# Eight-layer transformer kernel: other order of the first DMA issues, FP4 rounding without the exponent mask, evictions ahead of quantisation, barrier signal ahead of query issues

## The diff under test

SyncE's first issues come in another order: identity, the first tile of `x` (the other three of its slice in a load of their own), the gates, the transposed context, the six small weights of layer 1, the last seven gate segments, and the up weights behind the next slice of `x` and the masks. ScalarE issues the context rows and then six gate segments. VectorE's pass that masks the exponent is gone: ScalarE writes |y| times 2^22 as bf16 straight from y, and two equal steps of VectorE (maximum, subtract) round by it. In the first stage ScalarE runs the setup evictions of a step before its quantisation. SyncE signals the two barriers ahead of the first two query stackings and waits for the others after them.

```diff
@@ -40,7 +40,7 @@
 GT = T // G
 RING = 4
 MAGIC_INT = 1.5 * 2.0 ** 23
-MAGIC_E2M1 = 1.5 * 2.0 ** 22
+BINADE_E2M1 = 2.0 ** 22
 NUDGE = 1.0 - 2.0 ** -24
 
 
...
@@ -252,6 +251,15 @@
             nstage[name] = nstage.get(name, 0) + 1
             eng.wait_ge(stage_done, NENG * nstage[name])
 
+        def leave_stage(eng, name):
+
+            eng.drain().then_inc(stage_done, 1)
+            nstage[name] = nstage.get(name, 0) + 1
+
+        def enter_stage(eng, name):
+
+            eng.wait_ge(stage_done, NENG * nstage[name])
+
         waits_taken = sem("waits_taken")
 
         w_hi_done = sem("w_hi_done")
@@ -429,7 +437,7 @@
         sg = carve(work, at, (2, FI // 2))
         QW = D + FI
         yq = [carve(work, at, (QW,)) for _ in range(2)]
-        mq = carve(work, at, (QW,))
+        mq = carve(work, at, (QW,)).bitcast(BF16)[:, 0:QW]
         xhq = [carve(work, at, (D + FP,)) for _ in range(2)]
         hqT = carve(work, at, (FP // P, P))
         qsc = [carve(work, at, (64,)) for _ in range(2)]
@@ -511,6 +519,7 @@
         aux = [at[0] - 11 * D]
         raw_d = carve(work, at, (2, FP))
         wm = carve(work, at, (4 * D,))
+        wm_half = wm.bitcast(BF16)
         centred = wm[0:SK, 0:B * D].rearrange("p (b d) -> p b d", b=B)
         wsc = carve(work, at, (64,))
         winv = carve(work, at, (64,))
@@ -777,6 +786,10 @@
             link(dve, dve.tensor_scalar(sc, sc, 1.0 / 6.0, 1e-12, ALU.mult, ALU.max))
             link(dve, dve.reciprocal(inv, sc))
 
+        def round_step(dve, y, m):
+
+            return dve.scalar_tensor_tensor(y, m, BINADE_E2M1 + 2.0, y, ALU.max, ALU.subtract)
+
         FP4_PIECES = ((0, 4), (4, 8), (8, 11))
 
         def fp4_piece(n):
@@ -794,7 +807,7 @@
             y, cols = fp4_piece(n)
             nb = cols // QB
             y3 = y.rearrange("p (a b) -> p a b", b=QB)
-            sc, inv, m = wsc[:, 0:nb], winv[:, 0:nb], wm[:, 0:cols]
+            sc, inv, m = wsc[:, 0:nb], winv[:, 0:nb], wm_half[:, 0:cols]
             if stage == 0:
                 if n == 0:
                     dve.wait_ge(ld["fp4_gate"], 16 * GU_SEGMENTS)
@@ -806,21 +819,19 @@
                     link(dve, dve.memset(raw_d[:, 1, FI:FP], 0.0))
                 fp4_scale(dve, y, sc, inv)
             if stage == 1:
-                link(dve, dve.scalar_tensor_tensor(y3, y3, NUDGE, inv[:, :, None].to_broadcast([P, nb, QB]),
-                                                   ALU.mult, ALU.mult))
-                dve.tensor_scalar(m.bitcast(I32), y.bitcast(I32), 0x7F800000, None,
-                                  ALU.bitwise_and).then_inc(s["m_ready"], 1)
+                dve.scalar_tensor_tensor(y3, y3, NUDGE, inv[:, :, None].to_broadcast([P, nb, QB]),
+                                         ALU.mult, ALU.mult).then_inc(s["m_ready"], 1)
             if stage == 2:
                 dve.wait_ge(s["r_ready"], n + 1)
-                link(dve, dve.scalar_tensor_tensor(y, m, MAGIC_E2M1, y, ALU.add, ALU.add))
-                link(dve, dve.scalar_tensor_tensor(y, y, MAGIC_E2M1, m, ALU.subtract, ALU.subtract))
+                for _ in range(2):
+                    link(dve, round_step(dve, y, m))
             if stage == 3:
                 dve.tensor_tensor(y3, y3, sc[:, :, None].to_broadcast([P, nb, QB]), ALU.mult).then_inc(s["ready"], 1)
 
         def quantise_scalar(act, n):
-            m = wm[:, 0:fp4_piece(n)[1]]
+            y, cols = fp4_piece(n)
             act.wait_ge(q_s["m_ready"], n + 1)
-            act.activation(m, m, ACT.Relu, bias=minus_magic[:], scale=MAGIC_E2M1).then_inc(q_s["r_ready"], 1)
+            act.activation(wm_half[:, 0:cols], y, ACT.Abs, scale=BINADE_E2M1).then_inc(q_s["r_ready"], 1)
 
         def turn_gate_up(pe, dst, n, k):
             a, z = FP4_PIECES[n]
@@ -859,12 +870,13 @@
 
         GU_SEGMENTS = len(gate_up_segments()) // 2
 
-        def load_gate_up(eng, which, done):
-            for a, z in gate_up_segments():
-                if a // FI == which:
-                    src, q = fp4_in[which], a - which * FI
-                    eng.dma_start(raw_gu[a % P:a % P + z - a, a // P, :],
-                                  src[q % FR:q % FR + z - a, q // FR, :]).then_inc(done, 16)
+        ACT_SEGMENTS = 6
+
+        def load_gate_up(eng, which, done, first=0, last=None):
+            for a, z in [c for c in gate_up_segments() if c[0] // FI == which][first:last]:
+                src, q = fp4_in[which], a - which * FI
+                eng.dma_start(raw_gu[a % P:a % P + z - a, a // P, :],
+                              src[q % FR:q % FR + z - a, q // FR, :]).then_inc(done, 16)
 
         def bias_vector(dve):
             dve.wait_ge(q_s["tables"], 3)
...
@@ -1129,7 +1143,8 @@
                 if t == 12:
                     act.wait_ge(ld["bias"], 16)
                     act.copy(brow[:], braw).then_inc(q_s["tables"], 1)
-            load_gate_up(act, 0, ld["fp4_gate"])
+            act.dma_start(ctx1[:], ctx_r).then_inc(ld["ctx"], 16)
+            load_gate_up(act, 0, ld["fp4_gate"], last=ACT_SEGMENTS)
             act.wait_ge(ld["gate"], 16)
             act.activation(tg[:], small[:, 16:25], ACT.Tanh).then_inc(q_s["tables"], 1)
             for t in range(-2, T + 1):
@@ -1148,10 +1163,10 @@
                     act.wait_ge(s["s_read"], t + 1)
                     act.activation(pr0[p], bank[p][:, 0:SK], ACT.Exp, bias=small[:, p:p + 1],
                                    scale=rstd[:, slot:slot + 1]).then_inc(s["exp_done"], 1)
+                setup_units(t)
                 for part in part_steps(t):
                     if part % 4 == 1:
                         quantise_scalar(act, part // 4)
-                setup_units(t)
             for kt in range(0, FP // P, 2):
                 unit(take_down, kt)
             end_stage(act, "act")
@@ -1178,8 +1193,10 @@
                     dve.tensor_tensor(small[:, p:p + 1], small[:, 3:4], rstd[:, slot:slot + 1],
                                       ALU.mult).then_inc(s["s_read"], 1)
                 if has(t + 1):
-                    if (t + 1) % 4 == 0:
+                    if (t + 1) % 4 == 0 and t > -1:
                         dve.wait_ge(ld[f"x{(t + 1) // 4}"], 16)
+                    if t == 0:
+                        dve.wait_ge(ld["x0"], 16)
                     ln_stats(dve, t + 1, (t + 1) % GT, s)
                 parts = part_steps(t)
                 for part in parts[0:1]:
...
@@ -1901,8 +1918,8 @@
                 if has(t) or has(t + 3):
                     act.wait_ge(s["m_ready"], t + 4)
                     for a, z in offset_parts(t):
-                        act.activation(mq[:, a:z], mq[:, a:z], ACT.Relu, bias=minus_magic[:],
-                                       scale=MAGIC_E2M1).then_inc(s["r_ready"], 1)
+                        act.activation(mq[:, a:z], yq[p][:, a:z], ACT.Abs,
+                                       scale=BINADE_E2M1).then_inc(s["r_ready"], 1)
                 if has(t + 1):
                     wait(act, s["h_done"], t + 1)
                     act.wait_ge(s["gu_ready"], 2 * t + 3)
@@ -1960,14 +1977,12 @@
                 if has(t) or has(t + 3):
                     a, z = 0 if has(t + 3) else D, QW if has(t) else D
                     n = (z - a) // QB
-                    y, m = yq[p][:, a:z], mq[:, a:z]
+                    y = yq[p][:, a:z]
                     sc, inv = qsc[p][:, a // QB:z // QB], qinv[:, a // QB:z // QB]
                     y3 = y.rearrange("p (a b) -> p a b", b=QB)
                     fp4_scale(dve, y, sc, inv)
-                    link(dve, dve.scalar_tensor_tensor(y3, y3, NUDGE, inv[:, :, None].to_broadcast([P, n, QB]),
-                                                       ALU.mult, ALU.mult))
-                    dve.tensor_scalar(m.bitcast(I32), y.bitcast(I32), 0x7F800000, None,
-                                      ALU.bitwise_and).then_inc(s["m_ready"], 1)
+                    dve.scalar_tensor_tensor(y3, y3, NUDGE, inv[:, :, None].to_broadcast([P, n, QB]),
+                                             ALU.mult, ALU.mult).then_inc(s["m_ready"], 1)
                 if isinstance(t, int) and T - 3 <= t < T - 1:
                     ln_stats(dve, t - T + 3, t - T + 3, a_s[1])
                 if isinstance(t, int) and T - 2 <= t < T:
@@ -1984,8 +1999,8 @@
                     for b, e in offset_parts(t):
                         yb, mb = yq[p][:, b:e], mq[:, b:e]
                         dve.wait_ge(s["r_ready"], offsets.up())
-                        link(dve, dve.scalar_tensor_tensor(yb, mb, MAGIC_E2M1, yb, ALU.add, ALU.add))
-                        link(dve, dve.scalar_tensor_tensor(yb, yb, MAGIC_E2M1, mb, ALU.subtract, ALU.subtract))
+                        for _ in range(2):
+                            link(dve, round_step(dve, yb, mb))
                     wait(dve, s["tr_copied"], tr.n)
                     dve.tensor_tensor(xhq[p][:, a:z].rearrange("p (a b) -> p a b", b=QB), y3,
```

(29 more changed lines are left out.)

## The program it belongs to

```python
def fp4_quant_dequant(x):                       # blocks of 16
    scale = jnp.maximum(jnp.max(jnp.abs(xb), axis=-1, keepdims=True) / 6.0, 1e-12)
    xn = xb / scale
    idx = jnp.searchsorted(_MID, jnp.abs(xn))   # grid 0, .5, 1, 1.5, 2, 3, 4, 6
    return (_GRID[idx] * jnp.sign(xn) * scale).reshape(shape)

def fp4_linear(x, w):
    return jnp.einsum('bsk,nk->bsn', fp4_quant_dequant(x), fp4_quant_dequant(w))

def _L0_ffn_ref(x, w_gate, w_up, w_down):
    h = jax.nn.silu(fp4_linear(x, w_gate)) * fp4_linear(x, w_up)
    return fp4_linear(h, w_down)

x = x + tanh(g_xattn[0]) * _L0_xattn_ref(_layernorm(x), ctx_1024)
x = x + tanh(g_ffn[0])   * _L0_ffn_ref(_layernorm(x), ...)
...   # pairs 1, 2 and 3
```

## Where the time went without the edit

| | before |
|---|---|
| time, median of 3 runs | 1078.95 us (1070.32 to 1083.32) |
| profiled execution, its own time | 1082.48 us |
| its span | 1080.7 us |
| TensorE (PE) busy, share of the span | 1019.8 us, 94% |
| VectorE (DVE) busy | 769.9 us, 71% |
| ScalarE (ACT) busy | 547.4 us, 51% |
| granted TensorE clock, mean | 0.97 |
| the chain that ended last | PE 83%, DVE 7%, ACT 4%, SPq 2%, DMA 1% |
| PE busy tenths, slices 1 to 6 of 40 (27 us each) | 5 7 8 7 8 9 |
| DMA busy tenths, GB/s, slices 1 and 2 | 9 and 5, 278 and 133 |

### One profiled run, no edit

One profiled execution on the slowest core, in us unless ns is written; L12 is line 12 of the kernel. 1 busy time (PEld: TensorE's weight loads), 2 busy tenths in 40 slices (PEclk: granted clock), 3 DMA queues, 4 the chain that ended last, 5 costly groups with the idle time before them and its releaser, 6 DMA issues.

```text
span 1080.7 us, 19308 instructions
## 1 busy us (share of the span) xinstructions
PE 1019.8 (94%) x6248; PEld 879.3 (81%) x6248; DVE 769.9 (71%) x1744; ACT 547.4 (51%) x1488; POOL 193.7 (18%) x271
## 2 busy tenths in 40 slices
PE   5787899999999999989999979999999999999998
PEld 4666577777899888878999968999678888888887
DVE  5786989997888655478888855888474665655554
ACT  3577555533555565567766733666433234234222
POOL 3332211100110232253111100133240010000000
PEclk9898999999999999999999995999899999999999
DMA  9501010001412000000000012444131221221120
GB/s 278 133 10 43 1 13 1 8 12 30 137 59 64 25 13 1 1 2 1 1 0 0 2 29 61 118 116 122 40 99 54 62 82 41 69 78 60 60 77 30
DMA packets 50516, 54.87 MB, mean 51 GB/s; under 512 B 19411, under 2 KB 37661, under 8 KB 49674
## 3 DMA queue, kind: packets, MB, share of 16 engines
q1 hardware_dynamic: 49573, 53.25, 17.0%
q10 hardware_dynamic: 873, 0.72, 0.3%
HBM read 37.84 MB, written 2.58 MB: 37 GB/s over the span
## 4 chain that ended last, share of the span: by engine, by line
PE 83%; DVE 7%; ACT 4%; SPq 2%; DMA 1%; issue 1%; POOL 0%; PEldq 0%; ACTq 0%; DVEq 0%; PEld 0%
PE psum L2319 17%; PE psum L2330 9%; PE psum L395 6%; PE psum L1828 6%; PE psum L1366 6%; PE psum L1589 5%; PE psum L1565 4%; PE psum L2105 4%; PE psum L2121 4%; PE psum L1836 4%; PE psum L1354 3%; PE psum L1294 3%; PE psum L1345 2%; PE psum L1575 1%; PE psum L1606 1%
## 5 line engine op out<-in xcount | busy, mean ns | idle before, releaser
L320 POOL TENSOR_TENSOR rstd<-ve,mhalf 128x1 f32<-128x1 f32 x114 | 76.3, 670 | 537.6 <-DVE ve L315 537.6
L406 ACT COPY work<-psum 128x256 f32<-128x256 f32 (+2 forms) x241 | 99.6, 437 | 131.3 <-PE psum L395 129.5
L395 PE MATMUL psum<-ident,work 128*128 128x128 f32 (+2 forms) x596 | 102.3, 286 | 7.8 <-DVE work L1522 3.3
L2401 ACT CAST h_hi<-work 128x512 fp32r<-128x512 f32 x68 | 42.2, 621 | 122.8 <-DVE work L2472 95.7
L2462 DVE TENSOR_TENSOR work<-psum,work 128x512 f32<-128x512 f32 x68 | 46.9, 690 | 74.9 <-ACT work L2393 74.7
L395 PEld LDWEIGHTS psum<-ident,work 128*128 128x128 f32 (+2 forms) x596 | 72.0, 150 | 21.1 <-DVE work L1522 4.6
L2319 PE MATMUL psum<-x_hi,ew_hi 128*128 128x512 f32 (+1 forms) x272 | 87.3, 402 | 0.2
L2319 PE MATMUL psum<-x_lo,ew_hi 128*128 128x512 f32 (+1 forms) x272 | 85.3, 395 | 0.0
L2319 PE MATMUL psum<-x_hi,ew_lo 128*128 128x512 f32 (+1 forms) x272 | 84.8, 393 | 0.0
L1662 ACT ACTIVATE work<-psum,small 128x77 f32<-128x77 f32 x256 | 80.4, 348 | 3.9 <-DVE small L1699 3.3
L1828 PE MATMUL psum<-early,work 128*128 128x352 f32 x256 | 80.2, 467 | 1.4 <-ACT zone L634 0.9
(11 more groups left out here) (301 smaller groups left out, 2652.2 us busy)
## 6 DMA issues: line engine op xcount, KB each, us to landing
work<-expert_shares SPq DMA_DIRECT2D x64, 256.0 KB, 3.2
zq<-qT_hi SPq DMA_DIRECT2D x64, 128.0 KB, 3.2
early<-in_experts_in SPq DMA_DIRECT2D x17, 384.0 KB, 3.4
zq<-xT_lo SPq DMA_DIRECT2D x32, 128.0 KB, 3.0
x<-in_x_in SPq DMA_DIRECT2D x4, 512.0 KB, 7.2
early<-in_W_in SPq DMA_DIRECT2D x2, 1024.0 KB, 5.4
out_x<-x SPq DMA_DIRECT2D x3, 512.0 KB, 4.4
early<-in_Wk SPq DMA_DIRECT2D x1, 1024.0 KB, 6.5
```

The lines of the kernel that those rows point to most:

```text
L320: pool.tensor_tensor(rstd[:, slot:slot + 1], ve[:, slot:slot + 1], mhalf[:, 0:1], ALU.pow).then_inc(s["rstd_ready"], 1)
L395: last = pe.transpose(dst[0:rows, at:at + n], src, ident[0:n, 0:n])
L406: act.copy(dst, src).then_inc(s["tr_copied"], 1)
```

## Expected

The prediction took loads to bound the kernel's front and TensorE the later feed-forward tiles. Its terms, -4 - 3 + 1 = -6 us, led from 1079 to 1073 us; it forecast 1072 us, range 1063 to 1081.

## Timing with the edit

The edit saved 1.0% of the run time.

The changed kernel takes 1064.3 us (median of 17 runs, 1060.1 to 1069.52) against 1076.61 us (17 runs, 1068.9 to 1084.4) of the kernel before beside it. The ratio is 0.9898, 95% interval 0.987 to 0.9925: about 11 us less.

What follows compares the result with a forecast made beforehand.

Steps and rivals of the forecast that it cites:

- First loads: At the front, first matmul about 3.5 us sooner and most of a 0.87 us VectorE wait gone: about -4 us.
- No mask on VectorE: Mask time off the chain in two gate/up pieces and the first two feed-forward tiles, later tiles nothing: about -3 us.
- ScalarE's evictions ahead of its quantisation: First stage: banks freed about 1 us sooner in some steps, against quantisation some 2 us later in step 12: +1 us.
- SyncE's early signal at the two barriers: At the two stage borders, counted as nothing because VectorE, not SyncE, closed the first one.

## Looking back

### Why the prediction was right in its direction, and where its sum fell short

Said was 1072 us in a range of 1063 to 1081, from a sum of -6 us (which by itself gives 1073); measured were 1064.3 us, inside the range, and about -11 us. The main cause of the measured outcome is less waiting and less work on the way to the end, 7.5 us of it, and a higher granted clock of TensorE for the rest. Against the kernel before, the mean time fell by 11.6 us (1076.6 to 1065.0 us). Of these, 7.5 us are left at equal clock (1074.5 to 1066.9 us at a mean clock of 0.980); they come from the rounding, the loads and SyncE's early signal at the barrier ahead of the third attention. The other 4.0 us go with the mean granted clock, which rose from 0.9776 to 0.9822, at 0.87 us for each 0.001.

- **First loads, said -4: 2.5 us.** With the new order of loads alone the kernel took 2.5 us less at equal clock. The step was right: the first matmul came 4.04 us sooner in the whole change, where 3.5 were said, and VectorE's wait of 0.87 us for the last small weight went. The size missed a new wait: TensorE then stood 2.88 us (2.63 in the whole change) for the three tiles that had been split from the first one, so that the first scores came only 2.33 us sooner (2.50).
- **No mask on VectorE, said -3: 3.9 us.** With the new rounding alone the kernel took 3.9 us less at equal clock, ratio 0.9945 (0.9919 to 0.997). Taking the mask's time on the chain of waits, and nothing for the twelve later tiles of the feed-forward stage, where TensorE idles 0.0 us, came near.
- **ScalarE's evictions ahead of its quantisation, said +1, through one step of the weight preparation.** VectorE waited for the quantisation in three steps, 4.64, 3.05 and 6.33 us, more than was thought; yet with ScalarE's old order those waits fell from 15.4 to 2.8 us in all and the time by 0.5 us at equal clock, with an error of 0.7. The cost was no larger than said; the waits were mostly not what the end hung on.
- **SyncE's early signal at the two barriers, said 0. This step failed.** The prediction looked at the first barrier, which VectorE closed, and carried this over to the other one without looking at its rows. At the first one nothing was gained, as said: TensorE waits 0.62 us there before and 0.63 us after. At the other, ahead of the third attention, SyncE came last, 2.60 us behind VectorE's last work. With the early signal there alone the kernel took 2.6 us less at equal clock, as TensorE's wait fell from 3.87 to 1.59 us.
- **The clock was no term of the sum at all.** Before, TensorE idled 3.87 us at that barrier, and in the profiled execution its clock then stood at 0.52 for 24 us. With 16 extra matmuls in that idle time and nothing else changed, the mean clock rose from 0.9776 to 0.9831, with no gain at equal clock: idling there was what lowered it. In the whole change none of 17 runs lay below 0.974, against 17 of 63 before, and filling the remaining idle time there changes nothing. Which part of the change raises it is not settled: with the early signal alone the mean clock was 0.9776, with the whole change but for that signal 0.9777, in ten runs each, two of the latter at 0.968. The Trainium skill, page "TensorE: Matmul & The Clock Gate", section "HAM oscillation — how this bites in real kernels", describes such a mechanism for waits on transfers, a matmul engine that falls back to the slow clock while it waits for data; the 103 matmuls in 24 us at 0.52 behind the wait of 3.87 us, against 178 at 1.00, agree with it.

That the time at equal clock came so near the sum (7.5 us for 6 said) is in part luck: the loads gave 1.5 us less than their term, the rounding 0.9 and the barrier 2.6 us more than theirs. Without the higher clock the kernel would have come out near 1068 us, by the same slope.

Three things stay open. The three parts add up to 9.0 us at equal clock (2.6, 3.9 and 2.5) and the whole has 7.5, a difference of about twice its error of 0.8; ScalarE's new order may account for part of it, since with the old order the whole has 8.1, and then the difference is 0.9 with an error of 1.0. The whole change keeps an idle time of 1.56 us at the barrier, as the early signal alone did with 1.59 us, whose clock fell to 0.57 in the profiled execution; why the whole is spared was not shown. And with the new rounding alone the mean clock was 0.9808 in ten runs, none below 0.979, with the barrier's idle time as before; the kernel before beside it, at 0.9788, was itself above its mean of 0.9776, and whether the rounding had any part in the rest was not shown.

### What to carry to other kernels

Look at every barrier that a change touches, and at what closes it: an engine that only issues transfers should signal before it issues what belongs to the next stage, and a pause of TensorE of a few microseconds is priced with the matmuls behind it, which may run at half speed. Where executions of one kernel differ by a per cent or two, compare at equal granted clock and count the clock as a term of its own, since one profile against one profile may hide a part (here the first 280 us, 0.58 us in the profiles against some 6 us in the runs) or overstate another (here the barrier, 9 us of clock in the profiles against some 5 on average). Splitting a first load so that its head lands sooner needs its tail in time as well: here the head came 4 us sooner and the work behind it 2.5.

### What was not expected of the hardware

Behind the barrier TensorE stayed near half clock for 24 us although it was busy for 23.11 of them, and came back to full clock only then. With the new rounding alone and the same idle time before it (3.84 us) the clock fell as well, but was back at full after some 7 us, so that the 24 us ran at 0.87; with the early signal and 6 extra matmuls it was back after some 4 us. What ends such a stretch was not shown. The granted clock of one kernel differed between executions from 0.961 to 0.986, and one slope of 0.87 us for each 0.001 describes all ten kernels with 1.2 us of scatter. The Trainium skill, page "TensorE: Matmul & The Clock Gate", section "What's actually happening", says that the window in which the activity behind the clock is watched runs freely and does not start afresh with a kernel, so that the same kernel differs from run to run; the spread of 1068.6 to 1090.5 us of the kernel before fits this, though no run here shows the window itself.
